# Routing a mixture of experts by keys, with the routing interleaved into the shared network and the expert weights applied at the end

**Profiler page.** How to read it: one execution, slowest core, us unless ns; L and a number is a source line. 1 busy time by engine, 2 the same in 40 slices (tenths; PEclk the granted TensorE clock), 3 DMA queues, 4 the chain that set the end, 5 groups by cost and what they waited for, 6 DMA issues and landing times.

```text
span 609.0 us, 9584 instructions
## 1 busy us (share of the span) xinstructions
PE 527.9 (87%) x3398; PEld 400.8 (66%) x3398; DVE 245.3 (40%) x545; ACT 224.4 (37%) x531; POOL 236.1 (39%) x236
## 2 busy tenths in 40 slices
PE   2999999999999999979996898769999999999630
PEld 1878887888788888867555566556666566665420
DVE  5223421332133314466775878212222222222098
ACT  2533243324333332344775432004444444444200
POOL 2631031103110310014662244736777777777300
PEclk9999999999999999997999899789999999999855
DMA  8269821102100000000000100007999999997283
GB/s 277 85 239 413 263 88 36 36 1 69 34 0 0 0 0 1 1 1 0 1 2 29 42 1 0 1 26 212 293 289 285 282 289 278 269 283 249 89 337 100
DMA packets 34777, 74.58 MB, mean 122 GB/s; under 512 B 5035, under 2 KB 10389, under 8 KB 34485
## 3 DMA queue, kind: packets, MB, share of 16 engines
q1 hardware_dynamic: 28597, 62.04, 32.0%
q0 software_dynamic: 6144, 12.08, 6.9%
HBM read 59.93 MB, written 14.68 MB: 123 GB/s over the span
## 4 chain that ended last, share of the span: by engine, by line
PE 62%; DVE 11%; DMA 8%; POOL 7%; issue 6%; ACT 5%; SPq 0%; POOLq 0%; ACTq 0%; DVEq 0%
PE ps L1009 27%; PE ps L1258 7%; DMA xe<-h_rows,src_row 6%; PE ps L1274 5%; PE ps L1055 4%; DVE ysum L981 4%; PE ps L1042 3%; POOL y_rows L516 2%; PE ps L1285 2%; PE ps L1201 2%; PE ps L1128 2%; DVE aT_lo L772 2%; PE ps L1064 2%; POOL xe L510 2%; ACT aT_hi L561 2%
## 5 line engine op out<-in xcount | busy, mean ns | idle before, releaser
L407 POOL TENSOR_TENSOR w_lo<-w_raw,w_hi 128x1024 fp32r<-128x1024 f32 x16 | 38.1, 2388 | 173.2 <-ACT w_hi L549 173.2
L1258 PE MATMUL ps<-wgu_s,xeT 128*96 128x352 f32 x256 | 88.0, 466 | 0.0
L510 POOL DMA_INDIRECT xe<-h_rows,src_row x64 | 62.7, 979 | 32.3 <-issue 13.7
L954 DVE COPY xeT<-ps 128x192 f32<-128x192 f32 x64 | 22.9, 358 | 122.7 <-PE ps L1250 122.7
L516 POOL DMA_INDIRECT y_rows<-oe,dst_row x64 | 60.7, 949 | 25.8 <-issue 13.7
L1274 PE MATMUL ps<-wd_s,heT 96*96 96x256 f32 x256 | 65.8, 380 | 0.0
L1258 PEld LDWEIGHTS ps<-wgu_s,xeT 128*96 128x96 f32 x256 | 42.2, 166 | 24.2 <-issue 1.2
L1009 PE MATMUL ps<-w_hi,xT_hi 128*128 128x512 f32 x128 | 53.6, 419 | 0.0
L1009 PE MATMUL ps<-w_hi,xT_lo 128*128 128x512 f32 x128 | 50.2, 392 | 0.0
L1009 PE MATMUL ps<-w_lo,xT_hi 128*128 128x512 f32 x128 | 50.0, 391 | 0.0
L577 ACT ACTIVATE k_s<-ps 128x512 f32<-128x512 f32 x32 | 19.1, 598 | 70.8 <-PE ps L1009 70.8
(11 more groups left out here) (161 smaller groups left out, 1049.2 us busy)
## 6 DMA issues: line engine op xcount, KB each, us to landing
wgu_s<-in_wgu SPq DMA_DIRECT2D x64, 352.0 KB, 9.0
wd_s<-in_wd SPq DMA_DIRECT2D x64, 176.0 KB
y_rows<-zeros SPq DMA_DIRECT2D x16, 384.0 KB, 12.1
y_t<-y_rows SPq DMA_DIRECT2D x8, 768.0 KB, 5.8
w_raw<-in_wq SPq DMA_DIRECT2D x4, 512.0 KB, 6.0
w_raw<-in_wk SPq DMA_DIRECT2D x4, 512.0 KB, 3.9
w_raw<-in_wv SPq DMA_DIRECT2D x4, 512.0 KB, 4.9
w_raw<-in_wo SPq DMA_DIRECT2D x4, 512.0 KB, 3.6
```

The source lines that it names most:

```text
L407: pool.tensor_tensor(w_lo[:, part, :], w_raw[:, part, :], w_hi[:, part, :].bitcast(F32), ALU.subtract).then_inc(s["w_lo_ready"], 1)
L510: pool.indirect_dma_start(xe[:, e % RING, :], None, h_rows, bass.IndirectOffsetOnAxis(ap=src_row[:, e:e + 1], axis=0), bounds_check=row_bo ...
L1258: ins = pe.matmul(ps[0:CAP, e % 2, 0:2 * M], xeT[:, e % 2, k, :], wgu_s[:, e % RING, k * 2 * M:(k + 1) * 2 * M], start=(k == 0), stop=(k = ...
```

**Timings so far.**

| what | before |
| --- | --- |
| median of 3 runs (lowest to highest) | 615.6 us (606.83 to 617.12) |
| the profiled execution: time, span | 610.72 us, 609.0 us |
| busy share of the span: PE, DVE, ACT, POOL | 87%, 40%, 37%, 39% |
| chain that ended last, by engine | PE 62%, DVE 11%, DMA 8%, POOL 7%, issue 6%, ACT 5% |
| PEclk, last three of 40 slices | 8 5 5 |
| DMA, last twelve of 40 slices | 7 9 9 9 9 9 9 9 7 2 8 3 |

**Reference program.**

```python
logits = x @ gate_weight.T
scores = softmax(logits, axis=-1)                       # T x 64
group_scores = scores.reshape(T, NG, E // NG).max(axis=-1)
_, gidx = top_k(group_scores, TG)                       # 3 of 8 groups
tmp_scores = where(smask > 0, scores, 0.0)              # only the chosen groups
topk_w, topk_i = top_k(tmp_scores, K)                   # 6 experts for each token
flat = topk_i.reshape(-1)
pos = sum(cumsum(one_hot(flat)) * one_hot(flat)) - 1    # place in the expert's queue
slot = flat * C + minimum(pos, C - 1)                   # 96 slots for each expert
tok = arange(T * K) // K
buf = zeros(E * C, H).at[slot].set(x[tok])              # the last token wins the last slot
out = (silu(buf @ Wg) * (buf @ Wu)) @ Wd                # 64 experts, 96 rows each
y = sum(out[slot] * topk_w, over the 6 choices)
shared = silu(x @ Sg.T) * (x @ Su.T) @ Sd.T
return y + shared
```

**Change tried.**

- The six chosen experts of a token are sorted by number (`es`, a second top-eight). Queue positions are turned into keys, and one more top-eight over the keys gives the slot of each choice (`slot_k`); the big products and sums over 48 x 64 elements that gave it before are gone. The one-hot tables are in bf16 and are made in four parts.
- The two halves of the table's operand are laid by ScalarE and GpSimd, in parts, between pieces of the shared network. TensorE counts tokens and multiplies the table between the tiles of the shared network instead of behind it. The gathers wait for the source rows alone. The first expert's products still wait for the whole shared network.
- GpSimd no longer stages tokens or adds the shared result; VectorE adds it during the experts, and multiplies for the last two tiles.
- ScalarE only copies the experts' outputs. The weights are applied in the tail: three of the six rows by VectorE (multiply and add), three by TensorE through diagonal matrices that VectorE makes during the experts. The rows of one token now lie eight apart; all eight tiles have their own buffer and are read back without waiting for one another.

```diff
...
-YRING = 4
-Y_ROWS = T * TOPK
+YSTEP = 8
+PE_SUMS = 3
+Y_ROWS = T * YSTEP
+PAST = 1024
...
+        def y_of_tile(j):
+            return y_rows[j * P * YSTEP:(j + 1) * P * YSTEP, :].rearrange("(p k) n -> p (k n)", k=YSTEP)
...
-            def stage_tokens(j, i):
-                at_least(pool, s["sh_gu_made"], j - 1)
-                src = xnT[:, :, j * P:(j + 1) * P] if isinstance(j, int) else xnT[:, :, bass.ds(j * P, P)]
-                pool.tensor_copy(hT_j[:, i, :, :], src).then_inc(s["hT_staged"], 1)
...
+            def lay_codes(c):
+                n = slice(c * 2 * TOPK, (c + 1) * 2 * TOPK)
+                codes = pair_code[:, :, :].rearrange("p j (k a) -> p (j k) a", a=1)[:, n, :]
+                pool.tensor_tensor(what[:, n, 1, :], chosen_e[:, :, :, :].rearrange("p j k e -> p (j k) e")[:, n, :],
+                                   codes.broadcast_to([P, 2 * TOPK, E]), ALU.mult).then_inc(s["codes_laid"], 1)
+            for j in range(4):
+                multiply_shared(j)
             pool.wait_ge(s["chosen_ready"], 1)
-            pool.tensor_tensor(what[:, :, 0, :], chosen_e[:, :, :, :].rearrange("p j k e -> p (j k) e"),
-                               pair_no[:, :, :].rearrange("p j (k a) -> p (j k) a", a=1).broadcast_to([P, TILES * TOPK, E]),
-                               ALU.mult).then_inc(s["pairs_ready"], 1)
-            add_shared(TILES - 2, 0)
-            add_shared(TILES - 1, 1)
+            lay_codes(0)
+            lay_codes(1)
+            multiply_shared(4)
+            lay_codes(2)
+            lay_codes(3)
+            multiply_shared(5)
...
-            pool.wait_ge(s["tab_read"], 1)
+            pool.wait_ge(s["src_ready"], 1)
             for e in range(RING):
                 gather(e)
+            pool.wait_ge(s["dst_ready"], 1)
...
+            def lay_rows(c):
+                n = slice(c * 2 * TOPK, (c + 1) * 2 * TOPK)
+                nc.scalar.mul(what[:, n, 0, :], chosen_e[:, :, :, :].rearrange("p j k e -> p (j k) e")[:, n, :],
+                              row_in_tile[:, 0:1]).then_inc(s["rows_laid"], 1)
...
-                nc.scalar.mul(oe[:, e % RING, :], ps[0:CAP, 4 + e % 2, 0:D], w_slot[:, e:e + 1]).then_inc(s["oe_moved"], 1)
-            act.wait_ge(s["tab_read"], 1)
+                nc.scalar.copy(oe[:, e % RING, :], ps[0:CAP, 4 + e % 2, 0:D]).then_inc(s["oe_moved"], 1)
...
+            for j in range(TILES):
+                ins = nc.vector.max(es[:, j, :], i8f[:, j, :])
+            link(ins)
             each = [P, TILES, TOPK, E]
-            link(nc.vector.tensor_tensor(chosen_e[:, :, :, :], iota_e[:, :].rearrange("p (a b n) -> p a b n", a=1, b=1).broadcast_to(each),
...
-            link(nc.vector.tensor_reduce(mask[:, :, :], chosen_e[:, :, :, :].rearrange("p j k e -> p j e k"), AX.X, ALU.add))
-            nc.vector.tensor_copy(mask_b[:, :, :], mask[:, :, :]).then_inc(s["mask_ready"], 1)
...
+            nc.vector.tensor_tensor(chosen_e[:, :, :, :], iota_e[:, :].rearrange("p (a b n) -> p a b n", a=1, b=1).broadcast_to(each),
+                                    es[:, :, 0:TOPK].rearrange("p j (k a) -> p j k a", a=1).broadcast_to(each),
+                                    ALU.is_equal).then_inc(s["chosen_ready"], 1)
+            dve.wait_ge(s["chosen_ready"], 1)
+            h = TOPK // 2
+            link(nc.vector.tensor_tensor(half_sum[:, :, :, :], chosen_e[:, :, 0:h, :], chosen_e[:, :, h:TOPK, :], ALU.add))
+            link(nc.vector.tensor_tensor(mask_b[:, :, :], half_sum[:, :, 0, :], half_sum[:, :, 1, :], ALU.add))
+            nc.vector.tensor_tensor(mask_b[:, :, :], mask_b[:, :, :], half_sum[:, :, 2, :], ALU.add).then_inc(s["mask_ready"], 1)
+            dve.wait_ge(s["mask_ready"], 1)
+            keys = iota_key[:, :].rearrange("p (a n) -> p a n", a=1).broadcast_to(wide)
+            link(nc.vector.tensor_tensor(key[:, :, :], mask_b[:, :, :], keys, ALU.mult))
+            link(nc.vector.tensor_scalar(es_key[:, :, :], es[:, :, :], float(P), float(PAST), ALU.mult, ALU.add))
+            ranks = [P, TILES, TOPK, TOPK]
+            link(nc.vector.tensor_tensor(by_rank[:, :, :, :], es[:, :, 0:TOPK].rearrange("p j (k a) -> p j k a", a=1).broadcast_to(ranks),
+                                         i8f[:, :, 0:TOPK].rearrange("p j (a n) -> p j a n", a=1).broadcast_to(ranks), ALU.is_equal))
+            link(nc.vector.tensor_tensor(by_rank[:, :, :, :], by_rank[:, :, :, :],
+                                         v8[:, :, 0:TOPK].rearrange("p j (a n) -> p j a n", a=1).broadcast_to(ranks), ALU.mult))
+            link(nc.vector.tensor_reduce(w_pair[:, :, :], by_rank[:, :, :, :], AX.X, ALU.add))
...
             dve.wait_ge(s["pos_made"], 1)
...
-            link(nc.vector.tensor_tensor(slot_e[:, :, :, :], chosen_e[:, :, :, :],
...
-            link(nc.vector.tensor_reduce(slot_k[:, :], slot_e[:, :, :, :].rearrange("p j k e -> p (j k) e"), AX.X, ALU.add))
-            slots = [P, TILES * TOPK, CAP]
-            link(nc.vector.tensor_tensor(at_slot[:, :, :], iota_c[:, :].rearrange("p (a n) -> p a n", a=1).broadcast_to(slots),
...
+            link(nc.vector.scalar_tensor_tensor(out=key[:, :, :], in0=before, scalar=float(CAP - 1), in1=key[:, :, :],
+                                                op0=ALU.min, op1=ALU.add))
+            dve.wait_ge(s["more_ready"], 1)
+            link(nc.vector.scalar_tensor_tensor(out=seen[:, :, :], in0=before, scalar=float(CAP - 1), in1=more[:, :, :],
+                                                op0=ALU.is_ge, op1=ALU.min))
+            link(nc.vector.tensor_tensor(key[:, :, :], key[:, :, :], seen[:, :, :], ALU.add))
+            for j in range(TILES):
+                ins = nc.vector.max(key8[:, j, :], key[:, j, :])
+            link(ins)
+            link(nc.vector.tensor_tensor(slot_k[:, :, :], key8[:, :, 0:TOPK], es_key[:, :, 0:TOPK], ALU.subtract))
+            slots = [P, 2 * TOPK, CAP]
+            for c in range(TILES // 2):
+                n = slice(c * 2 * TOPK, (c + 1) * 2 * TOPK)
+                nc.vector.tensor_tensor(at_slot[:, n, :], iota_c[:, :].rearrange("p (a n) -> p a n", a=1).broadcast_to(slots),
+                                        slot_k[:, 2 * c:2 * c + 2, :].rearrange("p j (k a) -> p (j k) a", a=1).broadcast_to(slots),
+                                        ALU.is_equal).then_inc(s["at_ready"], 1)
...
+            tab_row, tab_code = ps[0:CAP, TAB, 0:E], ps[0:CAP, TAB, E:2 * E]
             dve.wait_ge(s["tab_made"], 1)
...
+            nc.vector.tensor_scalar(src_row[:, :], src_f[:, :], 0.0, None, ALU.max).then_inc(s["src_ready"], 1)
...
+            def lay_weight(n):
+                j, k = n // PE_SUMS, TOPK - PE_SUMS + n % PE_SUMS
+                nc.vector.tensor_scalar(diag[:, n, :], ident[:, :], w_pair[:, j, k:k + 1], None, ALU.mult).then_inc(s["diag_ready"], 1)
+            def add_shared(c):
+                dve.wait_ge(s["sh_moved"], 2 * c + 2)
+                two = slice(2 * c, 2 * c + 2)
+                nc.vector.tensor_tensor(x_s[:, two, :], x_s[:, two, :], sh_y[:, two, :], ALU.add).then_inc(s["sh_added"], 1)
...
-                dve.wait_ge(y_loaded[j % YRING], 16 * (j // YRING + 1))
-                link(nc.vector.tensor_reduce(ysum[:, j % 2, :], y_t[j % YRING][:, :].rearrange("p (k n) -> p n k", k=TOPK),
-                                             AX.X, ALU.add))
-                nc.vector.tensor_tensor(x_s[:, j, :], x_s[:, j, :], ysum[:, j % 2, :], ALU.add).then_inc(s["out_ready"], 1)
+                if 4 <= e < 4 + TILES * PE_SUMS:
+                    lay_weight(e - 4)
+                elif 40 <= e < 40 + TILES // 2:
+                    add_shared(e - 40)
+            dve.wait_ge(s["sh_added"], TILES // 2)
+            for c in range(TILES // 2):
+                for j in (2 * c, 2 * c + 1):
+                    dve.wait_ge(y_loaded[j], 16)
+                for k in range(TOPK - PE_SUMS):
+                    for j in (2 * c, 2 * c + 1):
+                        ins = nc.vector.scalar_tensor_tensor(out=x_s[:, j, :], in0=y_t[:, j, k, :], scalar=w_pair[:, j, k:k + 1],
+                                                             in1=x_s[:, j, :], op0=ALU.mult, op1=ALU.add)
+                    link(ins)
+                dve.wait_ge(s["over_made"], c + 1)
+                xs = x_s[:, 2 * c:2 * c + 2, :].rearrange("p a n -> p (a n)")
+                nc.vector.tensor_tensor(xs, xs, ps[:, c, :], ALU.add).then_inc(s["out_ready"], 2)
...
+            def count_tokens():
+                pe.wait_ge(s["mask_ready"], 1)
+                pe.wait_ge(s["consts"], 16)
+                masks = mask_b[:, :, :].rearrange("p j e -> p (j e)")
+                for bank, own, first, last in ((5, before_b, 0, TILES - 1), (6, after_b, 1, TILES)):
+                    pe.matmul(ps[:, bank, :], own[:, :], masks, start=True, stop=False)
+                    for i in range(first, last):
+                        others = slice((i + 1) * E, TILES * E) if bank == 5 else slice(0, i * E)
```

(175 more changed lines are left out.)

175 lines of the change are left out of this document (64 added, 111 removed).

**Estimate beforehand.** It took the order of work to bound the stage before the experts, transfers with GpSimd's descriptor work the experts, VectorE the tail; 16 + 8 = 24 us off 615.6 gave 591.6, said as 591 us, range 577 to 604 us.

**After the run.** Change in run time: -4.5%.

The kernel after takes 584.47 us (median of 4 runs, 582.45 to 590.35); the kernel before took 613.66 us beside it (4 runs, 606.83 to 617.12). The ratio is 0.955 with a 95% interval of 0.9492 to 0.9609. The profiled executions took 610.72 and 584.1 us, with spans of 609.0 and 582.4 us: 26.6 us, a little less than the 29.2 us between the medians, because the profiled run of before was one of its shorter ones. The ratios here leave out runs that took over 1.5% longer than the shortest of their kernel.

The account below looks back on a forecast made before the run.

Parts of the forecast that it names:

- the experts start 16 us earlier, near 391 us: Between logits and experts: TensorE is through at 386 us, the experts start near 391 instead of 407.5 us, giving 16 us.
- eight shared tiles and what stands between them: On TensorE ahead of the experts: a shared tile costs 2.60 us, some 0.6 us and 1.73 us; eight about 39 us.
- the stalls and the low clock cost 5 us: On TensorE ahead of the experts: some 5 us of stalls and low clock, from 386 us to near 391 us.
- The estimates for counting, 3 us, and for the table, 5 us: On TensorE ahead of the experts: an estimated 3 us for counting tokens and 5 us for the smaller table.
- the experts simply move forward: In the experts: they are paced as before and should move forward by the 16 us gained ahead of them.
- bound by transfers and GpSimd: In the experts: transfers and GpSimd's descriptor work bound them together, DMA share 0.97 at 282 GB/s, GpSimd 72.29 of 95 us.
- the tail is 8 us shorter: In the tail: VectorE's sums shrink, TensorE's clock rises within the first tiles, and the tail gets 8 us shorter.
- the strongest way to the other side: Experts start at 407 us as before, 32 tail products take 29 us at low clock: 618 us; slower by over 2% 0.03.
- reading back as the bound: In the tail: reading back 6.3 MB now sets the length, 16 to 18 us.

**Why the prediction came true, and where its terms were off.**

The change made the kernel 26.6 us shorter in the profiles, 582.4 us after 609.0. The main cause is the stage between the logits and the experts, 55.6 us instead of 71.1. TensorE's serial path through it lost a table product of 11.75 us in one piece, which is now 4.2 us of bf16 products between the shared tiles, and its waits for GpSimd, which had held up the shared tiles by 6.3 us and then laid the table's operand for 5.30 us. The tail gave 6.7 us, and as little as 1 us when TensorE's clock stays low. That gathers no longer wait behind the shared network is hardly part of it: with the table and so the gathers put back behind the shared network, the kernel took 586.19 us against 584.47, and from the logits to the end 247.2 us against 247.8.

**That the experts start 16 us earlier, near 391 us.** They started at 390.1 us; counted from the logits they start 15.6 us earlier. The forecast came from adding up TensorE's work, eight shared tiles and what stands between them, and that was the right sum to make, since TensorE's path sets the start. Two parts of the gain were measured alone. The kernel before with only GpSimd's adds of the shared result moved to VectorE, into the experts, went from 71.1 to 64.7 us: GpSimd's adds of 0.7 us had waited for VectorE's large products and took up to 4.58 us, and they held up the last shared tiles and the table's operand. Up to 1.7 of these 6.4 us is the clock of one shared product, 4.31 us in one profile and 2.60 in the other. With the table behind the shared network, f32 operands took 10.50 us and bf16 operands 2.70, and the stage 60.2 us instead of 52.8. Together that is 6.4 + 7.4 = 13.8 of 15.6 us, or some 12 without the 1.7. The two were not measured in one kernel, and they need not add up exactly. What the new way to the slots (sorted experts and keys instead of products over 48 x 64 elements) gave by itself was not tried; its slot tables are through 35.0 us behind the logits (369.57 less 334.57) where the old chain took 46.4 (382.89 less 336.44), and TensorE still waited 2.7 us for them.

**That the stalls and the low clock cost 5 us.** About right behind the table, and they are the price of the new order. TensorE waited 2.7 us for three of the four slot tables, then ran the next shared products at 3.52 and 3.02 us instead of 1.73 and 2.37, at a granted clock of 0.64. The first shared product, which the forecast counted at 2.60 us, took 5.05 us at a granted clock of 0.50. The estimates for counting, 3 us, and for the table, 5 us, were above the 1.7 and 4.2 us measured, so the errors partly cancel. And the stage is not fixed: in a second kernel with the same routing, which differs only in products added ahead of the tail, it took 52.6 us, as the first shared product took 4.16 us and the two behind the table 1.78 and 2.37. That 16 us and 15.6 us lie so close is therefore partly luck.

**That the experts simply move forward.** Nearly. They took 165.1 us instead of 167.5, and the first eight gathers have landed before TensorE asks. In two pairs of kernels that differ in the place of the table alone, with operands in bf16 and in f32, the early gathers are worth 2.1 and 2.8 us in this stage. The forecast took the experts as bound by transfers and GpSimd. It left TensorE out, which was busy 92.97 of the 95 us in the stretch that it read; in the chain of the kernel before from 410 to 570 us, TensorE's products have 57% of the time, the gathers' transfers 23% and GpSimd's issuing 14%. As the change leaves the number and size of all three alone, the conclusion held. Which of them sets the pace was not tried.

**That the tail is 8 us shorter, since the clock rises within the first tiles.** 6.7 us in the profile, where the clock rose within 5 us. The rise is not to be counted on: in the new tail on the old kernel, and in the kernel with the f32 table between the shared tiles, TensorE worked without a pause at half clock for 15 us, and the tail took 32.5 and 32.8 us. The forecast had that case as the strongest way to the other side, 32 products in 29 us; it is real in part, and costs 5 us and not the gain. The forecast also had reading back as the bound. In the profile of the kernel after it is not: from the first landing at 560.22 us the chain runs over TensorE's products alone, 560.35 to 578.90 us. Only in the kernel with products added to keep TensorE at work ahead of the tail, with the clock full and the tail 26.6 us, does the chain name reading back (20.3 us from first issue to last landing; 16 to 18 were said).

**The sum.** 16 + 8 = 24 us were forecast. The profiles have 15.6 + 6.7, with 2.4 in the experts that were not forecast and 1.9 that came ahead of the change; the medians lie 29.2 us apart. The time was forecast as 591 us from 615.6; it is 584.47, inside the range of 577 to 604.

**What to carry to other kernels.**

Put a number on what starts earlier only by asking what will wait for it: with the table behind the shared network and the first gather 15 us later, the experts started no later from the logits (52.8 us against 55.6), because TensorE's own work came last; 7.8 us more on TensorE's serial path there moved them by 7.4. The same product cost 7.4 us more in f32 where it stood alone and 1.3 us, or 4.3 against another profile, where it stood among other work, so weigh an operation in its place. Short GpSimd operations beside long two-input VectorE operations cost the length of the long one, so look for a small operation whose time varies by six times.

**What was not expected of the hardware.**

TensorE's granted clock behaves differently from run to run with the same instructions ahead of it. In the new tail TensorE first stands idle for some 9 us and is at 0.50; at full work it then came back to full speed within 5 us in the profiles of the kernel after and of the two kernels with the table put behind the shared network (operands in bf16 and in f32), but only after 15 us in two others, the old kernel with the new tail and the new kernel with an f32 table between the shared tiles. The whole difference, 27.1 to 27.2 against 32.5 to 32.8 us, is larger than several of the differences studied here. What sets the moment of the rise was not found. The spread between runs of one kernel may have this cause in part: of thirteen runs of the kernel before, the four with a mean granted clock of 0.949 or 0.950 took 609.20 to 613.57 us, and the nine with 0.943 to 0.947 took 613.39 to 618.47. But the longest of the four runs of the kernel after, 590.35 us, had 0.969 where the profiled one, 584.1 us, had 0.966, so the clock does not explain it all, and what part it has is not shown.
